# A spectral convolution: TensorE takes two tiles per round

## The chip, the cores and the metric

The kernel runs on one core of one Trainium2 chip. The metric is the device time of one execution in microseconds (us). The five engines of the core run their own instruction queues and meet through semaphores: TensorE (PE, with its weight loads shown apart as PEld), VectorE (DVE), ScalarE (ACT), GpSimd (POOL) and SyncE (SP), whose queue here issues all large DMA transfers.

## The reference

x has 16 images of 256 x 256 positions with 64 channels, in fp32. A two-dimensional real FFT is taken, 20 x 20 of its modes are mixed over channels by a complex kernel, all others are set to zero, and the inverse FFT is added to x times a 64 x 64 matrix and to x itself:

```python
fft = jnp.fft.rfftn(points, axes=(1, 2))
idx1 = jnp.concatenate([jnp.arange(H - M1 // 2, H), jnp.arange(0, M1 // 2)])
modes = fft[:, idx1, :M2, :]
modes = jnp.einsum('xyij,bxyj->bxyi', kernel, modes)
spec = jnp.zeros((B, H, Wr, C), dtype=fft.dtype)
spec = spec.at[:, idx1, :M2, :].set(modes)
ifft = jnp.fft.irfftn(spec, s=(H, W), axes=(1, 2))
return ifft + points @ w_lin.T + points
```

## The kernel before

The work has three stages, all matmuls in fp32. First, each image is read (64 MB in all) and its few modes are found: an h transform (L382), transposes (L398) and a w transform (L417). Second, the modes of all images are mixed over channels with the 400 complex 64 x 64 matrices, which are transposed on PE on the way (L367, L442, L455). Third, from some 774 us on, each image is read again and the output is made; this is the stage that the change touches.

The third stage works on tiles. A tile t of an image is one half of the rows (hh, 128 of them on the partitions) by 32 columns by 64 channels, 1 MB; two tiles that differ in hh share the same 32 columns. An image has 16 tiles, so the stage has 256. For each tile PE does four things:

- transposes (turn_x, L485): 16 transposes of 128 x 128 bring x into the PSUM banks 0 to 3, four to a bank; ACT copies each bank into xt (take_x, L617);
- h (inverse_h, L512): the inverse h transform from rows_now into banks 4 to 7; one matmul of the program is two in the trace, so 8 in the code are 16 there. Four groups g of rows of the array work on it, each for a bank of its own;
- w (inverse_w, L493): the inverse w transform of four channels of a later image, into banks 0 and 1; DVE copies the result into rows_all (take_group, L710), and POOL brings pieces of rows_all into rows_now (rows_of, L328). POOL also lays out what w reads (copy_group, L319, into copies);
- linear (L526): x times the matrix (with x itself added by the matrix), from xt onto banks 4 to 7 in two halves s: s = 0 for banks 4 and 5, s = 1 for banks 6 and 7.

Then the four banks are copied into the ring, in the place from which SP stores the tile (put_out, L164): DVE takes banks 4, 5 and 6, ACT takes bank 7. SP loads tile j + 4 when tile j's transposes are done (xt_done), and stores a tile when both engines' copies are done (out_dve, out_act).

The order of each engine's work is the order in which the code stands in its block; nothing reorders it but the semaphores' waits. The loops of the third stage run over quarters of an image, four tiles each; on PE a quarter is the function quarter. The semaphores that matter: xt_done (PE to ACT, a bank of transposes is full), xt_in (ACT to PE, it is emptied), unit_done (PE to DVE and ACT, a half of linear is done), out_dve and out_act (an output bank has been emptied; h waits for them before it writes that bank anew), b_in (DVE has taken the w result), iw_done (a w group is done). A wait followed by a nop is an instruction of its own in the queue.

Before the loop, the w transforms of the whole first image are done, in 16 groups.

## Time and profile before

| | us |
|---|---|
| median of 3 runs | 2175.64 (2174.15 to 2178.89) |
| the profiled execution | 2174.5 |
| its span, first to last instruction | 2172.7 |
| PE busy | 1932.2 (89%) |
| ACT busy | 898.6 (41%) |
| DVE busy | 694.8 (32%) |
| POOL busy | 223.5 (10%) |

All durations below come from the profiled execution. The span is the time between the first and the last instruction of the core; the execution's own time is 1.8 us longer. Busy times are unions of the instructions' times; an engine that waits in its queue is not busy. The granted clock is the share of 2.4 GHz that TensorE was given: 1.00 is 2.4 GHz, 0.50 is 1.2 GHz. In a timeline, instructions of one kind that follow each other are merged: the start, the length of the whole, and a count.

### The profile page before, as it was taken

To read this page: it belongs to the slowest core of one execution; us is meant where nothing else is said; L and a number is where in the kernel's file an instruction comes from. 1 tells how busy PE (TensorE), PEld (TensorE's weight loads), DVE (VectorE), ACT (ScalarE), POOL (GpSimd) and SP (SyncE) were. 2 spreads that over 40 slices of the span, in tenths; PEclk is the share of its full clock that TensorE was granted. 3 is DMA by queue.
4 is the path that set the end of the run, shared out by engine and by line. 5 is a ranking of instruction groups with operands and counts; after the bars stand their busy time and mean duration, and the time that the engine had idled before them with its cause. 6 is when DMAs were issued, how large, how long until landed. Compare 5 with 4: busy or idle time off the path is not lost.

```text
span 2172.7 us, 129253 instructions
## 1 busy us (share of the span) xinstructions
PE 1932.2 (89%) x56797; PEld 1395.2 (64%) x56797; DVE 694.8 (32%) x1200; ACT 898.6 (41%) x1566; POOL 223.5 (10%) x673
## 2 busy tenths in 40 slices
PE   4767767667669989999999999999999999999998
PEld 1433323324338867777777777777777777777777
DVE  0101001001012334444444444444444444444444
ACT  1333323323332224444444444444444444444444
POOL 0000000000001121111111111111111111111100
PEclk7989899988988979999999999999999999999999
DMA  9999999999995749999999999999999999999998
GB/s 397 421 422 422 422 422 422 422 422 422 422 364 111 186 181 384 387 388 390 386 387 388 388 389 388 388 390 389 387 390 388 389 389 387 388 388 387 389 387 317
DMA packets 163314, 819.57 MB, mean 377 GB/s; under 512 B 64493, under 2 KB 64853, under 8 KB 64981
## 3 DMA queue, kind: packets, MB, share of 16 engines
q1 hardware_dynamic: 163285, 819.16, 96.6%
q8 instruction: 21, 0.34, 0.1%
q14 instruction: 8, 0.07, 0.0%
HBM read 550.67 MB, written 268.44 MB: 377 GB/s over the span
## 4 chain that ended last, share of the span: by engine, by line
PE 78%; DMA 17%; issue 2%; ACT 1%; SPq 1%; POOL 0%; DVE 0%; ACTq 0%; DVEq 0%; POOLq 0%
PE banks L526 24%; PE banks L485 23%; DMA ring<-in_x 17%; PE banks L512 12%; PE banks L382 6%; PE banks L493 5%; PE banks L442 3%; PE banks L417 2%; PE banks L398 2%; PE banks L367 1%; SPq L208 1%; PE banks L455 1%; ACT spec L570 0%; ACT held L198 0%; POOL copies L319 0%
## 5 line engine op out<-in xcount | busy, mean ns | idle before, releaser
L526 PE MATMUL banks<-w_two,xt 64*64 64x64 f32 x32768 | 540.2, 220 | 1.2 <-issue 1.2
L617 ACT COPY xt<-banks 128x512 f32<-128x512 f32 x1024 | 526.3, 599 | 30.5 <-PE banks L485 30.5
L526 PEld LDWEIGHTS banks<-w_two,xt 64*64 64x64 f32 x32768 | 504.7, 135 | 27.3 <-issue 1.7
L485 PE MATMUL banks<-ident,ring 128*128 128x128 f32 x4096 | 506.4, 277 | 9.3 <-issue 2.8
L164 DVE COPY ring<-banks 128x512 f32<-128x512 f32 x768 | 483.2, 685 | 82.7 <-PE banks L526 75.0
L485 PEld LDWEIGHTS banks<-ident,ring 128*128 128x128 f32 x4096 | 445.8, 141 | 30.9 <-issue 17.1
L382 PE MATMUL banks<-ring,dft_h 128*32 128x512 f32 x2048 | 286.7, 694 | 193.2 <-DMA ring<-in_x 157.6
L164 ACT COPY ring<-banks 128x512 f32<-128x512 f32 x256 | 150.2, 587 | 707.7 <-PE banks L526 707.7
L710 DVE COPY held<-banks 117x256 f32 (+1 forms) x272 | 115.6, 425 | 727.9 <-PE banks L493 727.9
L382 PEld LDWEIGHTS banks<-ring,dft_h 128*32 128x32 f32 x2048 | 63.8, 119 | 385.4 <-issue 298.6
L512 PE MATMUL banks<-rows_now,inv_h 21*64 21x512 f32 x4096 | 287.2, 614 | 1.6 <-issue 1.6
L570 ACT COPY spec<-banks 128x512 f32<-128x512 f32 x128 | 132.9, 1038 | 349.3 <-PE banks L382 349.3
L319 POOL COPY copies<-spec 40x42 f32 (+1 forms) x512 | 129.1, 252 | 951.1 <-PE banks L493 896.3
L493 PEld LDWEIGHTS banks<-inv_w,copies 40*21 40x21 f32 x8704 | 77.6, 98 | 217.5 <-issue 211.6
L177 DVE COPY spec<-banks 128x336 f32<-128x336 f32 x64 | 47.6, 744 | 442.8 <-PE banks L398 437.6
L493 PE MATMUL banks<-inv_w,copies 40*21 40x64 f32 x8704 | 125.4, 225 | 4.7 <-POOL copies L319 2.2
L328 POOL COPY rows_now<-held 117x512 f32<-117x512 f32 x128 | 78.2, 611 | 237.0 <-DVE held L710 163.2
L417 PEld LDWEIGHTS banks<-dft_w,spec 128*64 128x64 f32 x2688 | 93.9, 137 | 12.7 <-issue 12.7
L417 PE MATMUL banks<-dft_w,spec 128*64 128x80 f32 x2688 | 96.5, 233 | 0.0
L512 PEld LDWEIGHTS banks<-rows_now,inv_h 21*64 21x64 f32 x4096 | 59.8, 130 | 45.6 <-issue 45.6
L398 PEld LDWEIGHTS banks<-ident,spec 128*128 128x128 f32 x512 | 61.5, 151 | 40.1 <-ACT spec L570 40.1
L398 PE MATMUL banks<-ident,spec 128*128 128x128 f32 x512 | 65.3, 291 | 18.1 <-ACT spec L570 18.1
(38 smaller groups left out, 347.7 us busy)
## 6 DMA issues: line engine op xcount, KB each, us to landing
ring<-in_x SPq DMA_DIRECT2D x512, 1024.0 KB, 9.2
out_y<-ring SPq DMA_DIRECT2D x256, 1024.0 KB, 7.0
ring<-in_k_re SPq DMA_DIRECT2D x20, 320.0 KB, 3.5
ring<-in_k_im SPq DMA_DIRECT2D x20, 320.0 KB, 4.2
dft_w<-in_t_w SPq DMA_DIRECT2D x1, 320.0 KB, 18.6
inv_h<-in_t_ih SPq DMA_DIRECT2D x1, 128.0 KB
inv_w<-in_t_iw SPq DMA_DIRECT2D x1, 104.0 KB
ident<-in_t_id SPq DMA_DIRECT2D x1, 64.0 KB, 18.4
```

The source lines that it names most:

```text
L164: return copy(dst, sub(bank[4 + 2 * s + r][:], 0, [[1, UW], [UW, C]]))
L319: pool.tensor_copy(dst, src).then_inc(copies_in, 1)
L382: last = pe.matmul(bank[t % 2][32 * g:32 * g + 32, :], dft_h[:, hh, :], tile[:, :, 16 * g:16 * g + 16], start=hh == 0, stop=hh == 1, tile_ ...
L398: last = pe.transpose(bank[2 + j % 4][:, P * q:P * (q + 1)], hrow[:, c16 * W + wh * P:c16 * W + (wh + 1) * P], ident[:])
L417: last = pe.matmul(bank[6 + k // 6][half * C:(half + 1) * C, at:at + 2 * MODES], hcol[:, (wh * ROWS + m) * C:(wh * ROWS + m + 1) * C], dft ...
L485: last = pe.transpose(bank[half][:, P * q:P * (q + 1)], ring[:, at:at + P], ident[:])
L493: last = pe.matmul(bank[first_bank + r][CLASS * g:CLASS * g + ROWS, cc * WCLASS:(cc + 1) * WCLASS], copies[HALF * r:HALF * r + MODES, v % ...
L512: last = pe.matmul(bank[4 + g][half * C:(half + 1) * C, :], inv_h[rows, hh, half * C:(half + 1) * C], rows_now[rows, par, :], start=True, ...
L526: last = pe.matmul(o, xt[rows, 2 * s + q // 4, at:at + C], w_two[rows, :], start=False, stop=q == UW - 1, skip_group_check=True, tile_posi ...
L570: act.copy(sub(hrow, t * TILE_W, [[1, TILE_W], [W, 16]]), bank[t % 2][:].rearrange("p (w c) -> p w c", c=16)).then_inc(h_evac, 1)
L617: act.copy(xt[:, half, :], bank[half][:]).then_inc(xt_in, 1)
L710: dve.tensor_copy(dst, src).then_inc(b_in, 1)
```

## The change

A round is now two tiles (hh = 0 and hh = 1 of the same columns) instead of one. PE transposes both tiles, does h of the first and linear of the first, then one w group of eight channels, then h and linear of the second. xt and copies double in size, so that both tiles' x fits. There are 8 w groups per image instead of 16, with twice the matmuls. h of the first tile has no waits of its own; they stand ahead of the last transposes of the second. h of the second tile waits in two steps, for banks 4 and 5, and then for banks 6 and 7. ACT copies bank 7 of the first tile only, after the eight xt copies of both tiles; DVE copies three banks of the first tile and four of the second.

```diff
@@ -43,7 +43,7 @@
 UNIT = 512
 UNITS = TILES * TILE // UNIT
 SLOTS_3 = 4
-GROUPS = TILES
+GROUPS = TILES // 2
 QUARTERS = TILES // 4
 UW = UNIT // C
 HALF = 64
...
@@ -112,8 +112,8 @@
         hrow = spec[:, 0:16 * W]
         hcol = spec[:, 16 * W:16 * W + 2 * ROWS * C]
 
-        xt = sb("xt", [P, 4, UNIT], F32)
-        copies = sb("copies", [PAIR, 2, HALF], F32)
+        xt = sb("xt", [P, 8, UNIT], F32)
+        copies = sb("copies", [PAIR, 2, P], F32)
         rows_now = sb("rows_now", [P, 2, UNIT], F32)
         credit = sb("credit", [P, 8], F32)
 
...
@@ -269,9 +269,11 @@
                         sp.nop(nofuse=True)
                         j2 = j + SLOTS_3
                         load_again(b if j2 < TILES else b + 1, j2 % TILES)
-                    sp.wait_ge(out_act, b * TILES + j + 2)
-                    sp.nop(nofuse=True)
-                    sp.wait_ge(out_dve, 3 * (b * TILES + j + 1) + 2)
+                    pair = b * (TILES // 2) + j // 2
+                    if j % 2 == 0:
+                        sp.wait_ge(out_act, pair + 2)
+                        sp.nop(nofuse=True)
+                    sp.wait_ge(out_dve, 7 * pair + (6, 10)[j % 2])
                     sp.nop(nofuse=True)
                     sp.dma_start(x_tile(out, b, j), slot(j % SLOTS_3)).then_inc(stored[j % SLOTS_3], 16)
 
...
@@ -487,7 +487,7 @@
 
             def inverse_w(v, first_bank):
 
-                for cc in range(2):
+                for cc in range(4):
                     for g in range(4):
                         for r in range(2):
                             last = pe.matmul(bank[first_bank + r][CLASS * g:CLASS * g + ROWS,
...
@@ -501,11 +501,13 @@
             def inverse_h(Q, t):
 
                 hh, par = t % 2, t // 2
+                pair = 2 * Q + par
                 for g in range(4):
-                    if g == 2:
-                        pe.wait_ge(out_dve, 3 * (4 * Q + t) + 2)
+                    if g % 2 == 0 and hh == 1:
+                        pe.wait_ge(out_dve, 7 * pair + 5 + g // 2)
                         pe.nop(nofuse=True)
-                        pe.wait_ge(out_act, 4 * Q + t + 1)
+                    if g == 2 and hh == 1:
+                        pe.wait_ge(out_act, pair + 2)
                         pe.nop(nofuse=True)
                     rows = slice(CLASS * g, CLASS * g + ROWS)
                     for half in range(2):
...
@@ -515,7 +517,7 @@
                                          tile_position=(CLASS * g, half * C))
                 last.then_inc(now_used, 1)
 
-            def linear(s):
+            def linear(t, s):
 
                 for q in range(2 * UNIT // P):
                     for r in range(2):
...
@@ -523,30 +525,36 @@
                         for e in range(2):
                             o = sub(bank[4 + 2 * s + r][e * C:(e + 1) * C, :], q, [[UW, C]])
                             at = P * (q % 4) + e * C
-                            last = pe.matmul(o, xt[rows, 2 * s + q // 4, at:at + C], w_two[rows, :],
+                            last = pe.matmul(o, xt[rows, t % 2 * 4 + 2 * s + q // 4, at:at + C], w_two[rows, :],
                                              start=False, stop=q == UW - 1, skip_group_check=True,
                                              tile_position=(r * C, e * C))
                 last.then_inc(unit_done, 1)
 
             def quarter(Q):
 
-                for t in range(4):
-                    pe.wait_ge(x_in[SLOTS - SLOTS_3 + t], 16 * (Q + 2 * NB + 1))
-                    pe.wait_ge(b_in, 4 * Q + t + GROUPS)
-                    for half in range(3):
-                        turn_x(Q, t, half)
-                    pe.wait_ge(out_dve, 3 * (4 * Q + t) + 1)
-                    pe.wait_ge(now_in, 2 * Q + t // 2 + 1)
-                    pe.wait_ge(copies_in, 2 * (4 * Q + t + GROUPS + 1))
-                    turn_x(Q, t, 3)
-                    inverse_h(Q, t)
-                    pe.wait_ge(xt_in, 4 * (4 * Q + t) + 2)
+                for par in range(2):
+                    pair = 2 * Q + par
+                    for t in (2 * par, 2 * par + 1):
+                        pe.wait_ge(x_in[SLOTS - SLOTS_3 + t], 16 * (Q + 2 * NB + 1))
+                        if t % 2 == 0:
+                            pe.wait_ge(b_in, pair + GROUPS)
+                        for half in range(4):
+                            if t % 2:
+                                pe.wait_ge(xt_in, 8 * pair + half + 1)
+                            if t % 2 and half == 3:
+                                pe.wait_ge(out_dve, 7 * pair + 3)
+                                pe.wait_ge(now_in, pair + 1)
+                                pe.wait_ge(copies_in, 2 * (pair + GROUPS + 1))
+                            turn_x(Q, t, half)
+                    inverse_h(Q, 2 * par)
+                    linear(2 * par, 0)
+                    linear(2 * par, 1)
+                    pe.wait_ge(xt_in, 8 * pair + 8)
                     pe.nop(nofuse=True)
-                    inverse_w(t, 0)
-                    linear(0)
-                    pe.wait_ge(xt_in, 4 * (4 * Q + t) + 4)
-                    pe.nop(nofuse=True)
-                    linear(1)
+                    inverse_w(par, 0)
+                    inverse_h(Q, 2 * par + 1)
+                    linear(2 * par + 1, 0)
+                    linear(2 * par + 1, 1)
 
             for n in range(GROUPS):
                 pe.wait_ge(copies_in, 2 * (n + 1))
...
@@ -614,15 +622,16 @@
 
             def take_x(Q, t, half):
                 act.wait_ge(xt_done, 4 * (4 * Q + t) + half + 1)
-                act.copy(xt[:, half, :], bank[half][:]).then_inc(xt_in, 1)
+                act.copy(xt[:, t % 2 * 4 + half, :], bank[half][:]).then_inc(xt_in, 1)
 
             with act.Fori(0, QUARTERS * NB) as Q:
                 for t in range(4):
                     for half in range(4):
                         take_x(Q, t, half)
-                    act.wait_ge(stored[t], 16 * Q + 16)
-                    act.wait_ge(unit_done, 2 * (4 * Q + t) + 2)
-                    put_out(act.copy, Q, t, 1, 1).then_inc(out_act, 1)
+                    if t % 2 == 1:
+                        act.wait_ge(stored[t - 1], 16 * Q + 16)
+                        act.wait_ge(unit_done, 2 * (4 * Q + t))
+                        put_out(act.copy, Q, t - 1, 1, 1).then_inc(out_act, 1)
 
 
         @block.vector
...
@@ -687,7 +696,7 @@
                     kernels(2 * k + 2, 0)
                 take_spread(k)
 
-            dve.memset(credit[:, 2:3], 0.0).then_inc(out_dve, 2)
+            dve.memset(credit[:, 2:3], 0.0).then_inc(out_dve, 3)
             dve.wait_ge(w_turned, 1)
             for e in range(2):
                 half = slice(e * C, (e + 1) * C)
...
@@ -705,8 +714,8 @@
             def take_group(n, v, odd, first_bank):
 
                 dve.wait_ge(iw_done, n + 1)
-                src = sub(bank[first_bank][0:ROWSPEC, :], 0, [[UNIT, 2], [1, 2 * WCLASS]])
-                dst = sub(rows_all[0:ROWSPEC, :], odd * WCLASS * C + v * 4 * WCLASS, [[2 * WCLASS, 2], [1, 2 * WCLASS]])
+                src = sub(bank[first_bank][0:ROWSPEC, :], 0, [[UNIT, 2], [1, 4 * WCLASS]])
+                dst = sub(rows_all[0:ROWSPEC, :], odd * WCLASS * C + v * 8 * WCLASS, [[4 * WCLASS, 2], [1, 4 * WCLASS]])
                 dve.tensor_copy(dst, src).then_inc(b_in, 1)
 
             def take_out(Q, t, s, r):
...
@@ -717,11 +726,11 @@
                 take_group(n, n, 0, n % 2 * 2)
             with dve.Fori(0, QUARTERS * NB) as Q:
                 for t in range(4):
-                    n = 4 * Q + t + GROUPS
-                    take_group(n, 4 * (Q % QUARTERS) + t, (Q // QUARTERS + 1) % 2, 0)
                     dve.wait_ge(stored[t], 16 * Q + 16)
-                    for s, r in ((0, 0), (0, 1), (1, 0)):
+                    for s, r in ((0, 0), (0, 1), (1, 0), (1, 1))[:3 + t % 2]:
                         take_out(Q, t, s, r)
+                    if t % 2 == 0:
+                        take_group(2 * Q + t // 2 + GROUPS, 2 * (Q % QUARTERS) + t // 2, (Q // QUARTERS + 1) % 2, 0)
 
 
 def tables():
```

Three places show the order. The first is PE, from the middle of the second tile's transposes to the first h. Names are out<-in of a matmul; ident is the transposes' identity, ring holds x; what stands in brackets are the semaphores that the row waits for. Before, transposes, h and the waits ahead of it were:

```order
L485 MATMUL banks<-ident,ring 128x128 [waits b_in]
L485 MATMUL banks<-ident,ring 128x128 x11
L538 ISA
L539 ISA [waits out_dve]
L540 ISA [waits now_in]
L485 MATMUL banks<-ident,ring 128x128 [waits copies_in]
L485 MATMUL banks<-ident,ring 128x128 x3
L512 MATMUL banks<-rows_now,inv_h 64x512 x4
```

Now, from the second group of the second tile on:

```order
L485 MATMUL banks<-ident,ring 128x128 [waits xt_in]
L485 MATMUL banks<-ident,ring 128x128 x3
L543 REGISTER_ALU
L485 MATMUL banks<-ident,ring 128x128 [waits xt_in]
L485 MATMUL banks<-ident,ring 128x128 x3
L543 REGISTER_ALU
L545 ISA [waits xt_in]
L546 REGISTER_ALU [waits out_dve]
L547 ISA [waits now_in]
L485 MATMUL banks<-ident,ring 128x128 [waits copies_in]
L485 MATMUL banks<-ident,ring 128x128 x3
L514 MATMUL banks<-rows_now,inv_h 64x512 x8
```

Each group of four transposes of the second tile waits for ACT's copy, and the first h stands whole behind them.

The second place is PE as well, around h (L512, now L514), w (L493) and linear (L526, now L528). Before:

```order
L512 MATMUL banks<-rows_now,inv_h 64x512 x4
L506 REGISTER_ALU
L508 REGISTER_ALU [waits out_dve]
L512 MATMUL banks<-rows_now,inv_h 64x512 [waits out_act]
L512 MATMUL banks<-rows_now,inv_h 64x512 x3
L543 ISA
L493 MATMUL banks<-inv_w,copies 21x64 [waits xt_in]
L493 MATMUL banks<-inv_w,copies 21x64 x15
L526 MATMUL banks<-w_two,xt 64x64 x32
L547 REGISTER_ALU
L526 MATMUL banks<-w_two,xt 64x64 [waits xt_in]
L526 MATMUL banks<-w_two,xt 64x64 x31
```

Now, from the first tile's linear to the second tile's:

```order
L528 MATMUL banks<-w_two,xt 64x64 x64
L552 REGISTER_ALU
L493 MATMUL banks<-inv_w,copies 21x64 [waits xt_in]
L493 MATMUL banks<-inv_w,copies 21x64 x31
L507 REGISTER_ALU
L514 MATMUL banks<-rows_now,inv_h 64x512 [waits out_dve]
L514 MATMUL banks<-rows_now,inv_h 64x512 x3
L507 REGISTER_ALU
L510 REGISTER_ALU [waits out_dve]
L514 MATMUL banks<-rows_now,inv_h 64x512 [waits out_act]
L514 MATMUL banks<-rows_now,inv_h 64x512 x3
L528 MATMUL banks<-w_two,xt 64x64 x64
```

Between a linear and the h that follows it there stood the next tile's transposes; now, ahead of the second h, there stands w alone.

The third place is DVE, which copies w's result into held (L710, now L719) and the output banks into the ring (L164). Before, for two tiles:

```order
L710 ISA [waits iw_done]
L710 ISA
L710 COPY held<-banks 117x256
L722 ISA
L713 ISA [waits stored0]
L164 COPY ring<-banks 128x8x64 [waits unit_done] x2
L713 REGISTER_ALU
L164 COPY ring<-banks 128x8x64 [waits unit_done]
L707 REGISTER_ALU
L710 ISA [waits iw_done]
L710 COPY held<-banks 117x256
```

Now, for the first tile and the start of the second:

```order
L722 ISA [waits stored0]
L164 COPY ring<-banks 128x8x64 [waits unit_done] x2
L722 REGISTER_ALU
L164 COPY ring<-banks 128x8x64 [waits unit_done]
L716 ISA
L719 ISA [waits iw_done]
L719 ISA
L719 COPY held<-banks 117x512
L722 ISA [waits stored1]
L164 COPY ring<-banks 128x8x64 [waits unit_done] x2
L722 REGISTER_ALU
L164 COPY ring<-banks 128x8x64 [waits unit_done] x2
```

The copy of w's result has moved behind the first tile's three output copies, and the second tile has four.

## Rows read from the trace of the kernel before

**Rows 1.** The page's slices, 40 equal ones: busy tenths, granted clock, DMA.

```profile
PE   4767767667669989999999999999999999999998
...
PEclk7989899988988979999999999999999999999999
DMA  9999999999995749999999999999999999999998
```

**Rows 2.** Stretches: length, busy us (instructions) by engine, clock, DMA share, GB/s.

```profile
100.00:600.00 500.00, 344.39 (x4146) 169.92 (x4144) 46.85 (x74) 152.66 (x174) 0.00 (x0) 0.91 1.01 422
1200.00:1500.00 300.00, 298.02 (x10652) 233.81 (x10652) 129.04 (x223) 146.06 (x279) 44.83 (x138) 1.00 1.00 388
```

**Rows 3.** Waits of PE and PEld, 800 to 2165 us: total, times, longest.

```profile
PE banks L485 <- issue: 2.8, 17, 0.2
...
PEld banks L493 <- issue: 205.3, 253, 0.8
PEld banks L512 <- issue: 42.5, 253, 0.3
PEld banks L485 <- issue: 17.1, 63, 0.3
```

**Rows 4.** Timeline from 1500 us: start, length, engine, line, work, count, [idle <-releaser].

```profile
1503.29 1.97 PE L485 MATMUL banks<-ident,ring 128*128 128x128 f32 x16
...
1503.98 2.05 ACT L617 COPY xt<-banks 128x512 f32<-128x512 f32 x4
...
1505.18 0.23 PEld L512 LDWEIGHTS banks<-rows_now,inv_h 21*64 21x64 f32 x16 [0.17 <-issue]
1505.18 1.11 PE L512 MATMUL banks<-rows_now,inv_h 21*64 21x512 f32 x16
...
1506.23 0.45 PE L493 MATMUL banks<-inv_w,copies 40*21 40x64 f32 x32
...
1506.60 2.10 PE L526 MATMUL banks<-w_two,xt 64*64 64x64 f32 x128
...
1507.83 0.61 POOL L328 COPY rows_now<-held 117x512 f32<-117x512 f32 x1
1507.83 1.89 DVE L164 COPY ring<-banks 128x512 f32<-128x512 f32 x3 [0.38 <-PE banks L526]
...
1508.63 1.97 PE L485 MATMUL banks<-ident,ring 128*128 128x128 f32 x16
1508.77 0.59 ACT L164 COPY ring<-banks 128x512 f32<-128x512 f32 x1 [2.73 <-PE banks L526]
```

**Rows 5.** Timeline of the mixing stage: two copies and the matmuls that wait for them.

```profile
687.66 0.40 DVE L677 TENSOR_TENSOR ring<-banks,ring 128x160 f32<-128x160 f32 x1
...
688.20 2.51 PE L442 MATMUL banks<-ring 128*64 128x16 f32 x80 [0.44 <-ACT ring L183]
...
756.60 0.40 DVE L677 TENSOR_TENSOR ring<-banks,ring 128x160 f32<-128x160 f32 x1
757.05 0.83 PEld L455 LDWEIGHTS banks<-ident,ring 128*104 128x104 f32 x8 [1.67 <-DVE ring L677]
```

**Rows 6.** The waiting instructions ahead of h, 1500 to 1520 us: durations, first and last start.

```profile
L507 PEldq EVENT_SEMAPHORE  x3: 51/51/51, 1504.4 to 1515.1; - x3
L509 PEldq EVENT_SEMAPHORE  x3: 51/51/51, 1504.6 to 1515.3; - x3
```

**Rows 7.** Timeline at the stage's two ends.

```profile
759.00 1.18 POOL L319 COPY copies<-spec 40x42 f32<-40x42 f32 x4 [10.28 <-DVE spec L189]
...
774.47 3.67 PE L485 MATMUL banks<-ident,ring 128*128 128x128 f32 x16 [0.58 <-DVE held L710]
...
2166.42 1.89 DVE L164 COPY ring<-banks 128x512 f32<-128x512 f32 x3 [0.38 <-PE banks L526]
2167.37 0.59 ACT L164 COPY ring<-banks 128x512 f32<-128x512 f32 x1 [2.75 <-PE banks L526]
```

**Rows 8.** A long run of transposes, and the clock (third last number) in three stretches.

```profile
210.85 3.71 PE L398 MATMUL banks<-ident,spec 128*128 128x128 f32 x32 [1.14 <-ACT spec L570]
...
209.50:214.50 5.00, 3.86 (x38) 3.48 (x34) 2.58 (x4) 3.25 (x4) 0.00 (x0) 1.00 1.01 421
214.50:218.00 3.50, 3.50 (x33) 0.95 (x32) 0.43 (x1) 1.87 (x2) 0.00 (x0) 1.00 1.01 421
774.00:782.00 8.00, 7.44 (x168) 5.55 (x169) 1.45 (x4) 2.35 (x4) 2.73 (x8) 0.66 0.33 112
```

**Rows 9.** The page's groups (busy, mean ns, idle), and a DMA issue (us to landing).

```profile
L164 DVE COPY ring<-banks 128x512 f32<-128x512 f32 x768 | 483.2, 685 | 82.7 <-PE banks L526 75.0
L710 DVE COPY held<-banks 117x256 f32 (+1 forms) x272 | 115.6, 425 | 727.9 <-PE banks L493 727.9
...
L493 PE MATMUL banks<-inv_w,copies 40*21 40x64 f32 x8704 | 125.4, 225 | 4.7 <-POOL copies L319 2.2
...
ring<-in_x SPq DMA_DIRECT2D x512, 1024.0 KB, 9.2
```

## What was predicted

> **What bounds the kernel now.** I read the page's head first. The reader is to see there that TensorE (PE) is busy nine tenths and more from slice 16 on, at a granted clock of 9 tenths or more, while the DMA row is as full [rows 1]. So the second look is for which of the two sets the pace in the stage that the change touches, some 1,390 of 2,173 us. The stretches say it: in 1200 to 1500 us PE is busy 298.0 of 300 us and the DMA moves 388 GB/s, where the reading stage, which waits for DMA, reaches 422 GB/s [rows 2]. The waits of PE agree: from 800 to 2165 us it waits for nothing that the profile shows, least of all a load; all it has are pauses marked "issue", the weight loads' 0.8 us behind each h transform and 63 pauses of 0.27 us (17.1 us over 63), one for each turn of the loop of four tiles [rows 3]. PE's own order of work is therefore the bound, and one tile's row of it, read from the timeline, is the yardstick [rows 4]: 16 transposes start at 1503.29, the h transform at 1505.18, the w transform at 1506.23, linear at 1506.60, the next tile's transposes at 1508.63. That is 1.89 + 1.05 + 0.37 + 2.03 = 5.34 us for a tile, 10.68 for two, without a single wait for another engine.
>
> **The change, part by part.** No arithmetic goes or comes: per two tiles there are the same 32 transposes, two h, the same w matmuls in one group instead of two, two linear. What moves is the order, and with it who must be done before whom.
>
> The transposes of two tiles now follow each other. The second sixteen cost less than 1.89, since no change of matmul kind stands behind the first: 32 in a row took 3.71 us in the reading stage [rows 8], 16 took 1.97 [rows 4], so sixteen more are 1.74. They wait for ScalarE (ACT), group of four by group of four, because they write the banks that ACT is just emptying. ACT's four copies start 0.69 after the first transpose and end at 0.69 + 2.05 = 2.74 [rows 4]. The last group of the second tile would start after 28 transposes of 0.109 (1.74 / 16), at 3.05, and carries three waits more behind that one: 2.74 + 0.14 + 2 x 0.1 = 3.08 by the prices below. So this costs between nothing and 0.1 us per two tiles; I take nothing and keep the 0.1 for the range.
>
> First h and first linear follow without a wait: 1.05 (the step from h to w, now to linear, behind the same drain) and 2.03. The w group holds twice the matmuls: 0.37 plus something between 0.23 (0.45 for 32, less the 0.22 that one takes by itself, [rows 4, 9]) and a whole 0.37; I take 0.24, which makes 0.61. Without any wait a round would be 1.89 + 1.74 + 1.05 + 2.03 + 0.61 + 1.05 + 2.03 = 10.40, that is 0.28 less than 10.68.
>
> Now the wait that is added. The second h writes the four banks into which the first linear has just written, so it needs them emptied. Today a whole run of transposes (1.89) stands between a linear and the next h; in the new order only the w group stands there (0.61). VectorE (DVE) empties three of the four banks. Measured from the start of a linear at 1506.60: the first copy starts at 1.23 (its half of linear must be done), three copies take 1.89, so the second is done at 1.23 + 0.60 + 0.69 = 2.52 and the third at 3.12; ACT empties the fourth bank from 2.17 to 2.76 [rows 4, 9]. The first half of h needs the second copy, and could start at 2.03 + 0.61 = 2.64: it is on time within 0.1. The second half needs the third copy. Behind that stand, in PE's queue, two instructions that carry a wait each and then the matmul. The price of one such wait is read in the mixing stage: the copy at 687.66 ends at 688.06 and the matmuls that wait for it through such an instruction start at 688.20, so 0.14 [rows 5]. The two waits ahead of h are dispatched 0.2 apart (1504.4 and 1504.6, [rows 6]). So the second half of h starts at 3.12 + 0.14 + 0.20 = 3.46, against 2.64: PE stands for 0.82 us in each round. The bounds for the release: 0.05, as where the wait sits on the matmul itself (copy ends 757.00, transposes start 757.05, [rows 5]), and the 0.34 taken; the queue's order argues for the latter.
>
> Does the first half, running ahead, win that back? No: sixteen matmuls on all row groups start within 0.23 us (their weight loads, [rows 4]) and still take 1.05, so the groups run side by side, and the late two need the full 1.05 by themselves. Queued behind the waiting h on PE are the second linear and the next round's transposes; behind those wait ACT, SP's next loads and DVE, all of which only have more room.
>
> The sum: 1.89 + 1.74 + 1.05 + 3.46 + 1.05 + 2.03 = 11.22 us per round, 0.54 more than 10.68. There are 128 rounds: +69 us.
>
> The rest lies beside this. DVE has four copies for the second tile, done at 1.23 + 3 x 0.60 + 0.69 = 3.72 after its linear's start; the first h of the next round asks for them 2.03 + 3.05 after it. The bigger copy of the w result (between 0.42 for half its width and 0.69, [rows 4, 9]) follows DVE's third copy and ends near 3.9, long before the next round at 3.46 + 1.05 + 2.03 = 6.54. GpSimd prepares its two wider copies a round or more ahead. On SP's queue the load for an odd tile is now issued behind the even tile's store, some 8 us into the round; it is used two rounds later, about 16 us on, and lands in 9.2 [rows 9]. At the ends: the w groups ahead of the stage, 759.00 to 774.47 with 32 GpSimd copies of about 0.3 us [rows 7], become 16 copies of between 0.25 (half the width) and 0.61 (the wider rows_now copy, [rows 4]), part of it covered by PE's own pauses: between 5 us less and 1 more, I take 2 less. After the last linear one DVE copy more (0.60) stands ahead of the last store, where ACT's ran beside it [rows 7].
>
> From the profiled execution's 2174.5 us (span 2172.7 and 1.8 around it; 1.1 under the median of 2175.64): 2174.5 + 69 - 2 + 0.6 = 2242 us.
>
> **The rivals.**
> The stall does not come, because the copies are done in time or PE's release is immediate: then the saved changes of kind are all that is left, 10.40 per round, 2174.5 - 128 x 0.28 - 1.4 = 2137 us, faster. It decides if the third copy releases PE by 2.64 after linear's start. For it speaks that the sum without the wait is shorter; against it, that DVE's copies are back to back (0.60 apart) and the third cannot end before 3.12. The Trainium skill's page TensorEngine Tiling (Array Packing), section Key Properties, says that a switch of tiling mode drains TensorE; eight switches per two tiles become six, and by that rule alone this rival's time comes out.
>
> A cousin of it: no stall, but the DMA holds the pace. 4.19 MB per round in 10.40 us would be 403 GB/s, above the 388 at which the DMA row already shows a share of 1.00 [rows 2]; at 390 the round is 10.75, so 2174 to 2184 us, no change or a little slower. Against it: 422 GB/s in the reading stage.
>
> Both the stall and ACT's pace bind: the second tile's transposes stand 0.1 or 0.15 behind ACT's copies in each round, 11.32 to 11.37, 2255 to 2261 us. For it speaks that ACT needs about 0.49 per copy and PE 0.44 per group.
>
> TensorE's clock falls. In 209.5 to 214.5 us, which held 32 transposes in one go, the granted clock was 1.00, and in the stretch behind it 1.00 too [rows 8]: that is 2.4 GHz kept through as long a run as the new order has. Where sixteen transposes ran mostly at the lower level (774 to 782 us, mean 0.66), they took 3.67 instead of 1.97; that on half the transposes is 128 x 1.70 = 218 us more, 2460. The Trainium skill, TensorE: Matmul & The Clock Gate, Part 4, says that transposes do not hold the clock up as other matmuls do; these rows do not bear it out.
>
> **How the numbers follow.** Forecast (stall of 0.82 per round) 80%, with its own spread: the release at 0.05 instead of 0.34 gives 0.29 x 128 = 37 less, 2205; ACT's 0.1 gives 13 more, 2255, and a little for the loop's edge. ACT and stall together 10%, no stall 5%, no stall with DMA 3%, clock 2%. The range goes from 2205 to 2265. A measurement of this kernel tells from no change what exceeds about 0.2% (4 us): slower 0.92, within it 0.03, faster 0.05.
>
> **What would show it.** In the new profile PE should have an idle time before the second tile's h, about 0.8 us in each of 128 rounds, put down to DVE's copy into the ring (or shown as "issue" of the weight load); the time from a first linear to the second one should be 3.46 + 1.05 = 4.5 us, a round 11.2; from the first transpose of a round to its first h 3.6; the DMA some 373 GB/s at the same clock of 1.00. A round at 10.4 with no idle time ahead of h would make the forecast wrong, as would a round over 11.5.

## The result and the profile after

The changed kernel takes 2233.57 us (median of 4 runs, 2232.63 to 2234.85), the kernel before 2176.16 (2174.15 to 2178.89) beside it. The two medians are 57 us apart, a quotient of 1.026; the ratio on record is 1.0288 with a 95% interval of 1.0267 to 1.0309, that is 58 to 67 us. The two profiled executions differ by 58.8 us.

The page of the kernel after, its slices, to be laid beside [rows 1]:

```profile
PE   4767667676679899999999999999999999999998
...
PEclk7989899998989899999999999999999999999999
DMA  9999999999986489999999999999999999999997
```

At this grain nothing has changed: TensorE is as full as before and at the same clock. The stretch of [rows 2] and the waits of [rows 3] say more, both of the kernel after (the waits from 800 to 2165 us again; total, times, longest):

```profile
1200.00:1500.00 300.00, 298.12 (x10232) 230.28 (x10234) 134.21 (x212) 121.34 (x238) 32.14 (x76) 1.00 0.98 371
```

```profile
PEld banks L528 <- issue: 195.6, 241, 0.8
PEld banks L514 <- issue: 71.9, 241, 0.4
...
PEld banks L485 <- issue: 17.0, 61, 0.3
PE banks L485 <- issue: 2.9, 16, 0.2
```

PE counts as busy 298.12 of 300 us, yet it gets through 10232 matmuls where it did 10652. The busy share hides the loss, since a group of matmuls counts as busy as long as one of them runs; the count, and the DMA's 371 GB/s instead of 388, show it. Among the waits, the 0.8 us that stood ahead of w now stand ahead of linear (behind each h, as before), and the row of h (L514) has risen from 42.5 to 71.9 us. Half of its 241 pauses are the 0.17 us at the first h; the other half are 0.43 us, and those are new. No row names a load or a copy by DVE.

One round from the timeline of the kernel after (start, length, engine, work, count, idle before):

```profile
1501.88 3.71 PE L485 MATMUL banks<-ident,ring 128*128 128x128 f32 x32
1502.57 4.01 ACT L625 COPY xt<-banks 128x512 f32<-128x512 f32 x8 [4.65 <-PE banks L485]
...
1505.52 1.11 PE L514 MATMUL banks<-rows_now,inv_h 21*64 21x512 f32 x16
...
1506.56 2.10 PE L528 MATMUL banks<-w_two,xt 64*64 64x64 f32 x128
1507.79 1.89 DVE L164 COPY ring<-banks 128x512 f32<-128x512 f32 x3 [4.43 <-PE banks L528]
...
1508.59 0.84 PE L493 MATMUL banks<-inv_w,copies 40*21 40x64 f32 x64
1508.72 0.58 ACT L164 COPY ring<-banks 128x512 f32<-128x512 f32 x1 [2.15 <-PE banks L528]
1509.36 0.21 PEld L514 LDWEIGHTS banks<-rows_now,inv_h 21*64 21x64 f32 x8
1509.36 1.75 PE L514 MATMUL banks<-rows_now,inv_h 21*64 21x512 f32 x16
...
1509.99 0.23 PEld L514 LDWEIGHTS banks<-rows_now,inv_h 21*64 21x64 f32 x8 [0.43 <-issue]
...
1511.04 2.10 PE L528 MATMUL banks<-w_two,xt 64*64 64x64 f32 x128
```

The next round's transposes start at 1513.07, so this round takes 11.19 us. The second h is the place to look at: its first eight weight loads start at 1509.36, the other eight at 1509.99, and its matmuls last 1.75 us where those of the first h last 1.11. DVE's three copies end at 1507.79 + 1.89 = 1509.68, and the second half of h starts 0.31 behind that. The two waiting instructions ahead of it stand in the trace too, from 1506 to 1511 us (durations, first and last start; the first start of L508 is that of the wait ahead of the first half):

```profile
L508 PEldq EVENT_SEMAPHORE  x2: 51/51/51, 1509.2 to 1509.7; - x2
...
L511 PEldq EVENT_SEMAPHORE  x1: 51/51/51, 1509.9 to 1509.9; - x1
```

The first of them runs as soon as DVE's copy ends, the second 0.2 later, and h right behind that.

The whole difference lies in this stage. Its start in the two profiled executions, first of the kernel before, then of the one after:

```profile
759.61 1.29 PE L493 MATMUL banks<-inv_w,copies 40*21 40x64 f32 x64 [1.47 <-POOL copies L319]
```

```profile
753.61 3.08 PE L493 MATMUL banks<-inv_w,copies 40*21 40x64 f32 x182 [1.61 <-POOL copies L321]
...
767.98 5.85 PE L485 MATMUL banks<-ident,ring 128*128 128x128 f32 x32 [0.80 <-DVE held L719]
```

From the first transposes (774.47 before, [rows 7], 767.98 after) to the end of the span (2172.7 and 2231.5) it is 1398.2 and 1463.5 us: 65.3 more. The w groups ahead of it take 14.86 before and 14.37 after: 0.5 less. All that lies before these was not touched and is 6.0 us shorter; in the twelve executions profiled for this study the first of these w groups starts anywhere from 751.2 to 762.9 us. The spans differ by those 58.8 us: 65.3 - 0.5 - 6.0.

### The profile page after: what moved, and what is told of

Same layout as the page of the kernel before. It is cut to its first block, busy times and chain, and to the rows that moved or that the text cites. A ratio compares the mean times of both kernels' runs of the same rounds, so it can differ in the third digit from the quotient of the medians.

```text
span 2231.5 us, 126684 instructions
## 1 busy us (share of the span) xinstructions
PE 1988.6 (89%) x56797; PEld 1429.2 (64%) x56797; DVE 749.9 (34%) x1192; ACT 816.1 (37%) x1438; POOL 177.6 (8%) x417
## 4 chain that ended last, share of the span: by engine, by line
PE 79%; DMA 17%; issue 3%; ACT 1%; SPq 1%; DVE 0%; POOL 0%; ACTq 0%; DVEq 0%; POOLq 0%
PE banks L528 23%; PE banks L485 21%; DMA ring<-in_x 17%; PE banks L514 16%; PE banks L382 6%; PE banks L493 5%; PE banks L442 2%; PE banks L417 2%; PE banks L398 2%; PE banks L367 1%; SPq L208 1%; PE banks L455 0%; ACT spec L578 0%; ACT held L198 0%; ACT ring L183 0%
## 5 line engine op out<-in xcount | busy, mean ns | idle before, releaser
L164 DVE COPY ring<-banks 128x512 f32<-128x512 f32 x896 | 559.7, 684 | 792.1 <-PE banks L528 792.1
L625 ACT COPY xt<-banks 128x512 f32<-128x512 f32 x1024 | 514.1, 626 | 598.6 <-PE banks L485 598.6
L528 PEld LDWEIGHTS banks<-w_two,xt 64*64 64x64 f32 x32768 | 502.5, 135 | 213.7 <-issue 213.7
L528 PE MATMUL banks<-w_two,xt 64*64 64x64 f32 x32768 | 538.1, 220 | 5.0 <-issue 5.0
L485 PE MATMUL banks<-ident,ring 128*128 128x128 f32 x4096 | 478.6, 275 | 10.0 <-issue 3.0
L514 PE MATMUL banks<-rows_now,inv_h 21*64 21x512 f32 x4096 | 368.0, 612 | 0.0
L164 ACT COPY ring<-banks 128x512 f32<-128x512 f32 x128 | 74.9, 585 | 281.9 <-PE banks L528 281.9
L514 PEld LDWEIGHTS banks<-rows_now,inv_h 21*64 21x64 f32 x4096 | 86.6, 129 | 89.8 <-issue 76.9
L493 PE MATMUL banks<-inv_w,copies 40*21 40x64 f32 x8704 | 116.7, 226 | 6.1 <-issue 4.4
L493 PEld LDWEIGHTS banks<-inv_w,copies 40*21 40x21 f32 x8704 | 93.2, 98 | 16.4 <-issue 5.2
L719 DVE COPY held<-banks 117x512 f32 (+1 forms) x136 | 94.0, 692 | 28.5 <-issue 16.9
L321 POOL COPY copies<-spec 40x84 f32 (+1 forms) x256 | 83.5, 326 | 58.7 <-POOL rows_now L330 22.4
```

The lines of the kernel that those rows point to most:

```text
L164: return copy(dst, sub(bank[4 + 2 * s + r][:], 0, [[1, UW], [UW, C]]))
L321: pool.tensor_copy(dst, src).then_inc(copies_in, 1)
L485: last = pe.transpose(bank[half][:, P * q:P * (q + 1)], ring[:, at:at + P], ident[:])
L493: last = pe.matmul(bank[first_bank + r][CLASS * g:CLASS * g + ROWS, cc * WCLASS:(cc + 1) * WCLASS], copies[HALF * r:HALF * r + MODES, v % ...
L514: last = pe.matmul(bank[4 + g][half * C:(half + 1) * C, :], inv_h[rows, hh, half * C:(half + 1) * C], rows_now[rows, par, :], start=True, ...
L528: last = pe.matmul(o, xt[rows, t % 2 * 4 + 2 * s + q // 4, at:at + C], w_two[rows, :], start=False, stop=q == UW - 1, skip_group_check=Tru ...
```

## The experiments

The theory: only the w group stands between the first linear and the second h, so h waits for DVE's third copy and then for two waiting instructions in PE's queue, and that is the whole loss. The rivals: the loss comes from elsewhere in the new round (the wide w groups, the merged transposes, ACT's eight copies); or the DMA would hold the round back even if the stall went. Each experiment ran beside the kernel before (2169.9 to 2172.8 us there).

### The DVE wait last and on the matmul itself (wait_last)

```diff
 for g in range(4):
-    if g % 2 == 0 and hh == 1:
-        pe.wait_ge(out_dve, 7 * pair + 5 + g // 2)
-        pe.nop(nofuse=True)
     if g == 2 and hh == 1:
         pe.wait_ge(out_act, pair + 2)
         pe.nop(nofuse=True)
+    if g % 2 == 0 and hh == 1:
+        pe.wait_ge(out_dve, 7 * pair + 5 + g // 2)
```

> The two waits ahead of the second half of the second tile's h change places: ACT's first, and DVE's last, without an instruction of its own, so that it sits on the matmul. Theory (the stall is the third DVE copy, ended 3.12 us after linear's start, plus 0.34 us for two waiting instructions behind it): the half starts at 3.19 instead of 3.46, a round is 10.92 instead of 11.19, 128 x 0.27 = 35 us less, 2199. Rival (the wide w group and its dispatch set when h starts, the waits stand in its shade): no change, 2233.

Measured: 2204.41 us (2197.65 to 2206.66), ratio 1.0145 (1.0118 to 1.0172). The timeline of this kernel around the second h:

```profile
1508.55 2.10 PE L527 MATMUL banks<-w_two,xt 64*64 64x64 f32 x128
1509.78 1.89 DVE L164 COPY ring<-banks 128x512 f32<-128x512 f32 x3 [4.25 <-PE banks L527]
...
1511.72 0.21 PEld L513 LDWEIGHTS banks<-rows_now,inv_h 21*64 21x64 f32 x8 [0.17 <-DVE ring L164]
```

The copies end at 1511.67 and the second half of h starts 0.05 later, 3.17 behind its linear where it was 3.43. The profile now names DVE as what it waits for, which the "issue" of the kernel after did not. Its stage takes 1428.8 us, 34.7 less than after, where 35 was expected; its total is 5 us above the 2199, as more time lies ahead of its stage. Half of the stage's 65.3 us was the time of the waiting instructions behind the copy.

### Both waits ahead of the whole h (one_place)

```diff
-    if g % 2 == 0 and hh == 1:
-        pe.wait_ge(out_dve, 7 * pair + 5 + g // 2)
+    if g == 0 and hh == 1:
+        pe.wait_ge(out_dve, 7 * pair + 6)
         pe.nop(nofuse=True)
-    if g == 2 and hh == 1:
         pe.wait_ge(out_act, pair + 2)
```

> Both waits of the second tile's h stand ahead of its first half, so h runs whole. Theory (only the late half counts; the early half's head start wins nothing): h starts at 3.46, the round stays 11.19, 2233 within 4 us. Rival (the early half takes work off the late one, as they share the array): up to 0.5 us more in a round, 2240 to 2300.

Measured: 2244.03 us (2241.16 to 2244.68), 1.0334 (1.0311 to 1.0357). The first h's linear starts at 1504.11, the whole second h at 1507.57 (3.46; its weight loads at 3.43, where the second half had them), the next linear at 1508.62: 4.51 instead of 4.48. The total lies in the rival's range, but the stage takes 1468.7 us, only 5.2 more than after; the rest of the 10 us lies ahead of the stage. So the head start of the first half of h is worth 0.03 us a round, nearly nothing, as the argument that the four groups run side by side had it.

### One copy twice (dve_twice)

```diff
 for s, r in ((0, 0), (0, 1), (1, 0), (1, 1))[:3 + t % 2]:
+    if t % 2 == 0 and s == 1:
+        dve.wait_ge(unit_done, 2 * (4 * Q + t) + s + 1)
+        dve.tensor_copy(sub(spare[:], 0, [[C, UW], [1, C]]),
+                        sub(bank[4 + 2 * s + r][:], 0, [[1, UW], [UW, C]]))
     take_out(Q, t, s, r)
```

> DVE copies the first tile's third bank twice, first into a spare buffer, then into the ring; all waits stay. Theory (the third DVE copy sets the round): 0.60 us more in each round, 128 x 0.60 = 77 us, 2310. Rival (PE's own dispatch and the w group set it, DVE has room): well under half of that, at most 2270.

Measured: 2323.93 us (one run). One round of this kernel:

```profile
1504.37 2.10 PE L529 MATMUL banks<-w_two,xt 64*64 64x64 f32 x128
...
1507.40 0.68 DVE L165 COPY ring<-banks 128x512 f32<-128x512 f32 x1
...
1508.40 0.23 PEld L515 LDWEIGHTS banks<-rows_now,inv_h 21*64 21x64 f32 x8 [1.03 <-issue]
...
1509.45 2.10 PE L529 MATMUL banks<-w_two,xt 64*64 64x64 f32 x128
```

The second linear starts 5.08 us behind the first instead of 4.48: a copy of 0.60 more on DVE is 0.60 more in the round. 128 of them are 77 us; the stage grew by 91. Some 11 of the other 14 lie in eight rounds of over 13 us in which the granted clock fell. Two stretches of this kernel (clock third last):

```profile
940.00:967.00 27.00, 26.34 (x922) 19.43 (x916) 14.08 (x23) 9.79 (x19) 1.26 (x3) 1.00 0.92 349
967.00:971.50 4.50, 4.50 (x137) 3.62 (x136) 1.43 (x3) 0.00 (x0) 2.52 (x6) 0.62 0.91 311
```

### Short copies (short)

```diff
-def put_out(copy, Q, t, s, r):
+def put_out(copy, Q, t, s, r, n=UW):
...
 def take_out(Q, t, s, r):
     dve.wait_ge(unit_done, 2 * (4 * Q + t) + s + 1)
-    put_out(dve.tensor_copy, Q, t, s, r).then_inc(out_dve, 1)
+    n = 1 if t % 2 == 0 and s + r == 1 else UW
+    put_out(dve.tensor_copy, Q, t, s, r, n).then_inc(out_dve, 1)
```

> DVE's second and third copy of the first tile move 64 columns instead of 512, so 7/8 of two banks of each first tile are left out of the output; waits and counts stay. Both are done some 2.5 us after linear's start, before w ends. Theory in its first form (copies alone stall PE): h starts whole at 2.80, a round is 10.53, 128 x 0.66 = 85 us less, 2148. Second form (the two waiting instructions between h's halves cost PE 0.4 us by themselves, even when nothing is late): the second half starts at 3.2, a round is 10.93, 2199.

Measured: 2203.58 us (2198.39 to 2208.67), 1.016 (1.0129 to 1.0191). The timeline of this kernel, the second h of one round and then the copies of the next:

```profile
1501.84 0.21 PEld L514 LDWEIGHTS banks<-rows_now,inv_h 21*64 21x64 f32 x8
...
1502.21 0.23 PEld L514 LDWEIGHTS banks<-rows_now,inv_h 21*64 21x64 f32 x8 [0.16 <-issue]
...
1510.18 2.10 PE L528 MATMUL banks<-w_two,xt 64*64 64x64 f32 x128
1511.41 1.16 DVE L164 COPY ring<-banks 128x512 f32<-128x512 f32 x3 [4.44 <-PE banks L528]
```

DVE is done 2.39 us behind linear's start and ACT at 2.75, before the first half of h starts (2.79), and still the second half starts 0.37 behind the first, where the sixteen weight loads of a first h all start within 0.23. With nothing left to wait for, the two waiting instructions between the halves hold the second one up by themselves. The halves of wait_last are 0.37 apart too, but there a single waiting instruction stands between them and the profile names DVE's copy; what an earlier copy would win there was not run. So the copies are not all of the loss: with them out of the way, but the waiting instructions left, the time is that of wait_last (the stage 1432.2 us against 1428.8).

### The order of before with the wide w groups (old_order)

```diff
 for t in range(4):
     pe.wait_ge(x_in[SLOTS - SLOTS_3 + t], 16 * (Q + 2 * NB + 1))
...
     turn_x(Q, t, 3)
     inverse_h(Q, t)
...
+    if t % 2 == 0:
+        inverse_w(t // 2, 0)
     linear(0)
...
     linear(1)
```

(The lines without a sign are those of the kernel before; w keeps its eight channels, in every second tile.)

> The order of the kernel before (a round is one tile), with the changed kernel's wide w groups alone: eight channels, done in every other round between h and linear, with the wide copies of DVE and GpSimd. Theory (the order, which puts h behind linear with only w between, costs the time; wide groups are neutral): two tiles take 2 x 1.895 + 2 x 1.044 + 0.77 + 2 x 2.03 = 10.71 us against 10.69, some 2 us in all, so 0.2% about the kernel before. Rival (wide groups and copies cost it): 2% or more above the kernel before.

Measured: 2171.79 us (10 runs) against 2169.88 (20), 1.001 (0.9997 to 1.0022). Its tile with a w group:

```profile
1501.37 1.97 PE L483 MATMUL banks<-ident,ring 128*128 128x128 f32 x16
...
1503.27 1.11 PE L510 MATMUL banks<-rows_now,inv_h 21*64 21x512 f32 x16
...
1504.31 0.84 PE L491 MATMUL banks<-inv_w,copies 40*21 40x64 f32 x64
...
1507.11 1.97 PE L483 MATMUL banks<-ident,ring 128*128 128x128 f32 x16
```

One tile takes 5.74 and one without w 4.97, together 10.71. The wide groups change nothing within 0.2%; the loss lies in the new order with its waits.

### Two copies each, one place to wait (act_two)

```diff
-    if g % 2 == 0 and hh == 1:
-        pe.wait_ge(out_dve, 7 * pair + 5 + g // 2)
-        pe.nop(nofuse=True)
-    if g == 2 and hh == 1:
-        pe.wait_ge(out_act, pair + 2)
+    if g == 0 and hh == 1:
+        pe.wait_ge(out_act, 2 * pair + 3)
         pe.nop(nofuse=True)
+        pe.wait_ge(out_dve, 6 * pair + 5)
...
-            put_out(act.copy, Q, t - 1, 1, 1).then_inc(out_act, 1)
+            for s in range(2):
+                act.wait_ge(unit_done, 2 * (4 * Q + t) - 1 + s)
+                put_out(act.copy, Q, t - 1, s, 1).then_inc(out_act, 1)
...
-    for s, r in ((0, 0), (0, 1), (1, 0), (1, 1))[:3 + t % 2]:
+    for s, r in ((0, 0), (1, 0)) if t % 2 == 0 else ((0, 0), (0, 1), (1, 0), (1, 1)):
```

> The changed kernel with ACT copying the first tile's second and fourth bank and DVE the first and third, and with both waits in one place ahead of the second h, DVE's on the matmul itself. Theory (h starts at the last copy or at its own dispatch, whichever is later): the last copy ends at 2.16 + 0.02 + 0.69 = 2.87, h starts whole at 2.93 to 3.0 instead of 3.46, a round is 10.67 to 10.73, 60 to 66 us below the changed kernel, so within 0.5% of the kernel before. Rival (DVE's copies are not what h waits for, or ACT has no room for one more in time): above 2200.

Measured: 2183.8 us (7 runs, 2171.32 to 2185.33), 1.006 (1.0044 to 1.0077). The timeline of this kernel:

```profile
1506.60 2.10 PE L526 MATMUL banks<-w_two,xt 64*64 64x64 f32 x128
...
1508.76 0.69 DVE L164 COPY ring<-banks 128x512 f32<-128x512 f32 x1 [0.24 <-PE banks L526]
...
1509.58 0.24 PEld L512 LDWEIGHTS banks<-rows_now,inv_h 21*64 21x64 f32 x16 [0.28 <-DVE ring L164]
```

With two copies on each engine the last ends 2.85 behind linear's start, h stands whole at 2.98, and a round takes 10.74 (10.95 at the loop's edge). The stage takes 1404.7 us, so 58.8 of the 65.3 us are back and 6.5 are still lost; the total of 0.6% lies just outside the expected 0.5%. The profiled execution is the fastest of the seven, and its w groups start at 751.4 us, at the early end of the 751.2 to 762.9 above. How much of the 12 us by which the median lies above it stands ahead of the stage is not in this trace.

### Two sets of banks, no wait ahead of h (banks), and the same with half the loads (light_banks)

```diff
-last = pe.matmul(bank[4 + g][half * C:(half + 1) * C, :],
+last = pe.matmul(bank[4 * (hh == par) + g][half * C:(half + 1) * C, :],
...
     if t % 2 == 0:
         pe.wait_ge(b_in, pair + GROUPS)
+        pe.nop(nofuse=True)
+        pe.wait_ge(out_act, pair + 1)
...
-inverse_w(par, 0)
 inverse_h(Q, 2 * par + 1)
+pe.wait_ge(out_dve, 7 * pair + 5)
+pe.nop(nofuse=True)
+inverse_w(par, 4 - 4 * par)
```

The second h now writes the banks of the transposes, which ACT has long emptied, and the roles change each round.

> The changed kernel with its banks alternating: the second tile's h and linear use the four banks that its own transposes have left, and the next two tiles' transposes use the other four; w follows the second h, into banks that DVE has emptied meanwhile. So no h waits for a copy of the linear just ahead of it. Theory (the stall was the whole loss, and two changes of matmul kind are saved): a round is 3.66 + 1.04 + 2.03 + 1.04 + 0.77 + 2.03 = 10.57 against 10.69, 15 us in all, 0.7% below the kernel before. Rival (the DMA cannot move 4.19 MB in 10.57 us, 397 GB/s; its row showed a share of 1.00 at 388): 10.75 a round, 0.4% above the kernel before.

Measured: 2197.71 us (6 runs), 1.0128 (1.0107 to 1.015): slower than before though the stall is gone, and by more than the rival's 0.4%. A stretch of this kernel, and the waits of its transposes from 810 to 2165 us (total, times, longest):

```profile
1200.00:1500.00 300.00, 291.11 (x10413) 229.93 (x10401) 136.84 (x218) 126.33 (x244) 34.14 (x81) 1.00 0.99 380
```

```profile
PEld banks L486 <- ACT xt L624: 32.7, 80, 0.8
...
PE banks L486 <- issue: 21.3, 61, 0.4
...
PE banks L486 <- DMA ring<-in_x: 5.7, 19, 0.5
PE banks L486 <- ACT xt L624: 3.9, 11, 0.4
```

PE now waits for loads, which it did in neither kernel. The largest row names ACT's copies instead. One such wait stands between the transposes of the first tile and those of the second:

```profile
1514.32 2.05 ACT L624 COPY xt<-banks 128x512 f32<-128x512 f32 x4 [3.81 <-PE banks L486]
...
1515.93 1.73 PEld L486 LDWEIGHTS banks<-ident,ring 128*128 128x128 f32 x16 [0.57 <-ACT xt L624]
```

The second tile's transposes need ACT's first copy, which had ended by 1514.9, a whole us earlier. They also need their tile's load: it was issued at 1500.71 and landed at 1515.82, and the transposes start 0.11 behind that. So it is the load that they wait for here. In 1200 to 2000 us loads land 15.4 us behind their issue, where the kernel before has 8.9. The rounds from the fifth to the nineteenth took 10.57 (10.97 to 11.03 at the loop's edge), later ones 11.06 on the mean. The second kernel halves the loads and leaves the rest:

```diff
-sp.dma_start(slot(s), x_tile(x, b, j)).then_inc(x_in[s], 16)
+part = x[bass.ds(b, 1), hh * P:(hh + 1) * P, wq * TILE_W:wq * TILE_W + TILE_W // 2, :].rearrange(
+    "b h w c -> h (b w c)")
+sp.dma_start(slot(s)[:, 0:TILE // 2], part).then_inc(x_in[s], 16)
```

> The kernel with alternating banks and the same halved loads. Theory (its PE order is the shorter one, 10.57 us a round, and only late loads held it at 11.05): PE waits for no load, and the time is 0.5 to 0.7% below the kernel before. Rival (something else in it holds PE, such as ACT's copies or the bursts of its own order): no faster than the kernel before.

Measured: 2172.07 us (10 runs), 0.9988 (0.9974 to 1.0001) of before. Its stretch and waits:

```profile
1200.00:1500.00 300.00, 295.05 (x10735) 237.02 (x10728) 141.04 (x224) 126.70 (x249) 35.27 (x84) 1.00 0.83 291
```

```profile
PEld banks L489 <- issue: 29.9, 62, 0.5
PE banks L489 <- issue: 21.7, 62, 0.4
```

With the loads out of the way no wait for them is left and a round inside the loop takes 10.57, so the transfers were what held the banks kernel back. Even so next to nothing is won, where 0.5 to 0.7% was expected: the round at the loop's edge takes 10.97 to 11.05, since the pause there is 0.5 us (29.9 over 62) instead of 0.27 [rows 3]. The mean round is 10.78 against 10.795. That the longer pause comes from the wait added ahead of the transposes is argued, not shown.

### The kernel before with half the loads (light_before), and with half of linear (half_linear)

The first has the edit of the loads above, in the kernel before.

> The kernel before with the output stage's loads cut to half of each tile (the other half of x is left as it was in the buffer), so the traffic is 3.15 MB for two tiles instead of 4.19. Theory (PE's order of work sets the pace before): no change within 0.3%. Rival (DMA sets it already): one or more per cent faster.

Measured: 2170.65 us (10 runs) against 2172.77 (19), 0.9991 (0.9977 to 1.0006). In 1200 to 1500 us PE does 10623 matmuls, the DMA moves 291 GB/s at a share of 0.82, loads land in 4.9 us, and the time stays. The kernel before is paced by PE.

```diff
-for q in range(2 * UNIT // P):
+for q in range(0, 2 * UNIT // P, 2):
```

> The kernel before with every second group of linear's matmuls left out (the output lacks half of x times the matrix), so PE needs about 8.7 us for two tiles instead of 10.7 while the traffic stays. Theory (reads and writes together have a ceiling of about 388 GB/s, at which the kernel before already runs): two tiles still take 10.7 to 10.85 us, within 0.5% of the kernel before. Rival (the ceiling is the reading stage's 422 GB/s): 4.19 MB in 9.9 us, 100 us less, about 2070.

Measured: 2145.81 us (2136.8 to 2160.78), 0.9885 (0.9833 to 0.9938): between the two expectations. Two stretches of this kernel, and a wait from 800 to 2165 us:

```profile
1200.00:1500.00 300.00, 249.97 (x7048) 183.08 (x7048) 122.30 (x222) 145.93 (x276) 44.28 (x137) 0.99 0.99 385
900.00:1200.00 300.00, 259.47 (x7425) 189.04 (x7424) 128.75 (x233) 153.11 (x290) 47.06 (x145) 1.00 1.01 413
```

```profile
PE banks L485 <- DMA ring<-in_x: 197.4, 224, 2.1
```

Here PE waits for loads in nearly every tile, so the DMA sets the pace. It carried 427 GB/s in the slices up to some 1070 us and 369 to 399 after that; what made it fall is open. At 385 GB/s the 8.39 MB of four tiles take 21.8 us, about one turn of the loop of the kernel before (four tiles of 5.40, 21.6): at that rate a shorter round of PE has nothing to win.

## Why the prediction was right, and where it was not

**What bounds the kernel.** PE's order of work, as read from [rows 2 to 4]: light_before bears it out. What the prediction did not see is how close the DMA stands behind it; banks and half_linear show that.

**The transposes.** From the first to h 3.64 us, predicted 3.63. ACT's eight copies end 1.06 behind the start of h (1502.57 + 4.01), and no transpose waits for them, so the rival of ACT's pace falls: its 0.1 or 0.15 would stand between 1501.88 and 1505.52. Two runs of sixteen take 3.78 in [rows 4], so merging them gave 0.14. The Trainium skill, TensorEngine Tiling (Array Packing), Key Properties, says that a change of tiling mode drains TensorE, and by that rule each change less should pay. The transposes agree with it; the merged w groups, which also make one change less, do not show it: 0.77 in old_order (5.74 - 4.97) against 0.74 for two of before.

**h and linear.** 1.04 and 2.03, predicted 1.05 and 2.03.

**The w group was mis-sized.** 0.77 (1508.59 to 1509.36) where 0.61 was taken and the interval ended at 0.74: 32 more matmuls cost 0.40, more than 0.37 for a group of their own. That this did not move the forecast is luck: the group lies beside DVE's copies, for which h has to wait anyway. But the rival without a stall was priced with it: its round is not 10.40 but 10.57, as light_banks shows, so its 2137 us was out of reach with any supply of loads.

**The stall.** DVE's third copy ends 3.12 behind linear's start, as predicted; the second half of h starts at 3.43 (predicted 3.46) and the next linear at 4.48 (4.51). The release was taken as 0.34 (0.14 and 0.20) and is 0.31; the 0.20 between the two waiting instructions is as taken. ([Rows 5] name ACT behind the 0.14, but by the code that matmul waits for DVE's result, ysum_in, as the prediction had it.) wait_last shows the other bound, 0.05. That DVE sets it is shown by dve_twice (0.60 for 0.60), that the order is the cause by old_order. The 0.03 less make 11.19 for 11.22 and, over 128 rounds, 4 of the 8 us by which the forecast of 2242 was too long. It is shown as "issue", not as a wait for DVE: the prediction left both open. The sign it named, about 0.8 us of idle time ahead of the second h, came out otherwise: w ends at 2.80 and not 2.64, the first half of h starts there, and the second 0.63 later, 0.43 of it a pause of the weight loads, while PE counts as busy.

What the prediction did not see is that the waiting instructions cost time even when nothing is late. Its rival without a stall asks only for copies that are done in time; in short they were, and a round took 10.93 instead of the rival's 10.40, of which 0.16 is the longer w group and 0.37 the pause between the halves.

**The ends.** The w groups ahead of the stage became 0.5 us shorter; 2 were taken, inside the bounds of 5 and -1. The 6 us by which the profiled execution was shorter lie before the change, in what varies from one execution to the next.

**The DMA.** 371 GB/s, predicted 373; in 1200 to 2000 us loads land in 9.4 us (8.9 before) and no wait names them. Moving the odd tile's load behind a store cost nothing.

**The clock.** One stretch of the kernel after:

```profile
799.00:2230.00 1431.00, 1417.25 (x48468) 1099.70 (x48460) 640.38 (x1012) 579.44 (x1134) 151.64 (x358) 1.00 0.97 368
```

The granted clock was 1.00, that is 2.4 GHz, through 1431 us with 32 transposes of 3.7 us in each of its rounds. The rival of a falling clock is out. The Trainium skill, TensorE: Matmul & The Clock Gate, Part 4, says that transposes do not engage the higher clock as other matmuls do; as a reason to expect a loss from longer runs of them, this trace does not bear it out.

**The rival of the DMA** was given a condition that did not occur, no stall. Where banks made it occur, it came out as that rival has it, and worse: 11.06 us a round where 10.75 was worked out.

## What to carry to other kernels

Before an order is changed, look for what stood between the reader of a buffer and its next writer: here a run of transposes of 1.89 us gave DVE the time for its copies, and a round with fewer changes of matmul kind, but without that run, lost 0.51 us. Put the wait for whatever comes last onto the consuming instruction itself, and order the others ahead of it; that alone halved this loss. And before a shorter round is priced, ask what the next engine or the DMA can supply at that pace: here the stall could be taken away altogether and next to nothing was left to win.

## What the runs showed of the hardware that was not expected

Two waiting instructions between the halves of h put the second half 0.37 us behind the first with nothing to wait for (short). In the kernel after they stand 0.2 apart. A wait on the matmul itself let it go 0.05 behind the copy (wait_last). The profile puts the former down to "issue", the latter down to DVE.

A w group of twice the matmuls costs a little more than twice one group (0.77 against 0.37). On the mean of 125 groups of the kernel after, the first 33 of its 64 weight loads start within 0.19 us, two gaps of 0.08 and 0.06 follow, and the last 29 starts take 0.25. What makes the gaps and the slower second half is open.

In dve_twice the granted clock fell to a mean of 0.62 in 967 to 971.5 us, after rounds in which the second half of h stood 1.03 us behind the first's weights; it did so in eight of 128 rounds that all had this pause, and in the kernel after, with 0.43 us, not once from 799 us on.

A DMA share of 1.00 did not mean that loads came late: at 388 GB/s and 1.00 the kernel before got them in 8.9 us and never waited, at 380 GB/s and 0.99 banks got them in 15.4 and did. Asked for 397 GB/s (4.19 MB in 10.57 us) the transfers gave less than at 388; why is open, as is the fall from 427 in half_linear.
